# Cross-attention and expert FFN on one core: the rows' normalisation of the first attention moved from POOL to DVE

### What does this kernel compute?

```python
x = x + xattn(ctx, layernorm(x))          # 64 examples, 64 rows of x and 64 of ctx each, width 128
x = x + ffn(layernorm(x))                 # self-attention with 16 heads, then 8 experts, one for each row

def xattn(x, latents, ...):               # first attention: 8 heads of 64
    xn = layer_norm(x, gamma_x, beta_x)   # (x - mean) * rsqrt(var + eps) * gamma + beta
    ln = layer_norm(latents, gamma_l, beta_l)
    q = ln @ Wq
    k_x, v_x = split(xn @ Wkv)            # k_x is then turned by rope
    k_l, v_l = split(ln @ Wkv)
    attn = softmax(q @ concat(rope(k_x), k_l).T / sqrt(64))
    return (attn @ concat(v_x, v_l)) @ Wo
```

### Which lines change?

`ln_apply` moves from POOL's program to DVE's, with the same operands. On POOL it stood in slot 0 behind `normalise`; on DVE it stands in slot 1, behind the residual. Its semaphores are the same, except that the no-operation ahead of it (`apart`) is gone. POOL keeps the scale (`ln_scale`) and the gain and offset (`ln_gain`, `ln_offset`, slot 2).

```diff
@@ POOL
-            def ln_apply(g, par):
-                pool.wait_ge(sc_ready, g + 1)
-                wait(pool, kvT_psum, g - 1)
-                wait(pool, kvu_ready, g - 1)
-                apart(pool)
-                for b in range(GB):
-                    last = pool.tensor_scalar(group(kvn[par], b), group(kvraw[par], b), mv[par][:, 2 * b:2 * b + 1],
-                                              sc[par][:, b:b + 1], ALU.subtract, ALU.mult)
-                last.then_inc(z_ready, 1)
...
-                if jj == 0 and valid(g + 2, GROUPS):
-                    ln_apply(g + 2, j // GB)
@@ DVE
+            def ln_apply(g, par):
+                dve.wait_ge(sc_ready, g + 1)
+                wait(dve, kvT_psum, g - 1)
+                wait(dve, kvu_ready, g - 1)
+                for b in range(GB):
+                    last = dve.tensor_scalar(group(kvn[par], b), group(kvraw[par], b), mv[par][:, 2 * b:2 * b + 1],
+                                             sc[par][:, b:b + 1], ALU.subtract, ALU.mult)
+                last.then_inc(z_ready, 1)
...
                 if j % 2 == 1 and valid(t_of(i, j, 3), TILES):
                     residual(t_of(i, j, 3))
+                if jj == 1 and valid(g + 2, GROUPS):
+                    ln_apply(g + 2, par)
```

### What does the profiler show before the change?

How to read it: one execution, slowest core, us unless ns; L and a number is a source line. 1 busy time by engine, 2 the same in 40 slices (tenths; PEclk the granted TensorE clock), 3 DMA queues, 4 the chain that set the end, 5 groups by cost and what they waited for, 6 DMA issues and landing times.

```text
span 671.1 us, 17581 instructions
## 1 busy us (share of the span) xinstructions
PE 580.0 (86%) x5605; PEld 456.1 (68%) x5605; DVE 407.7 (61%) x1084; ACT 382.0 (57%) x1113; POOL 442.4 (66%) x600
## 2 busy tenths in 40 slices
PE   2689999999999999999789999899899959988890
PEld 2467777777777777778545676676666745888780
DVE  1465667656655666556225888788888653555450
ACT  1256676666666776667515766567676522555450
POOL 5667666777676667773255667679896573666663
PEclk9989999999999999999998999799999678999996
DMA  4402456655444558990000000000001012222220
GB/s 173 172 17 78 200 158 165 165 165 154 125 123 116 140 165 237 276 251 1 1 0 2 2 2 2 1 26 18 28 24 34 26 70 90 81 84 77 75 68 8
DMA packets 46340, 60.44 MB, mean 90 GB/s; under 512 B 2612, under 2 KB 41783, under 8 KB 45760
## 3 DMA queue, kind: packets, MB, share of 16 engines
q1 hardware_dynamic: 43488, 53.26, 27.5%
q0 software_dynamic: 2784, 6.32, 2.7%
HBM read 18.26 MB, written 41.77 MB: 89 GB/s over the span
## 4 chain that ended last, share of the span: by engine, by line
PE 49%; DVE 14%; POOL 14%; issue 11%; DMA 7%; ACT 1%; POOLq 0%; DVEq 0%; SPq 0%; ACTq 0%
PE bank L1164 9%; DMA out<-qbd_all,ids 6%; DVE rs L865 6%; POOL kvn L498 6%; PE bank L1223 6%; PE bank L1214 5%; PE bank L1204 4%; PE bank L1316 4%; PE bank L1302 4%; PE bank L1292 4%; PE bank L1346 3%; PE bank L1195 3%; POOL out L646 2%; POOL pr L524 2%; POOL qbd_all L640 1%
## 5 line engine op out<-in xcount | busy, mean ns | idle before, releaser
L524 POOL TENSOR_TENSOR pr<-pr,rsum 128x512 f32<-128x512 f32 x64 | 66.7, 1043 | 63.4 <-DVE rsum L873 63.4
L1164 PE MATMUL bank<-kvT,pw 128*128 128x256 f32 x384 | 102.9, 394 | 2.1 <-ACT qbd_all L675 1.4
L667 ACT ACTIVATE pr<-bank,nmax 128x128 f32<-128x128 f32 x256 | 91.5, 390 | 3.1 <-DVE nmax L850 3.1
L865 DVE TENSOR_TENSOR rs<-bank,cst 32x512 f32<-32x512 f32 x128 | 87.9, 687 | 2.3
L850 DVE TENSOR_REDUCE nmax<-bank 128x4 f32<-128x512 f32 x64 | 41.2, 686 | 75.8 <-PE bank L1195 75.8
L686 ACT ACTIVATE prT<-bank 128x512 f32<-128x512 f32 x64 | 38.2, 597 | 75.4 <-PE bank L1204 75.4
L1164 PEld LDWEIGHTS bank<-kvT,pw 128*128 128x128 f32 x384 | 70.9, 198 | 11.5 <-ACT qbd_all L675 2.5
L1214 PE MATMUL bank<-prT,kvu 128*128 128x256 f32 x256 | 71.8, 403 | 3.5 <-ACT prT L686 3.5
L1223 PEld LDWEIGHTS bank<-wvo,uT 128*128 128x128 f32 x512 | 59.6, 191 | 11.9 <-ACT uT L695 11.9
L1223 PE MATMUL bank<-wvo,uT 128*128 128x128 f32 x512 | 65.7, 281 | 2.2 <-ACT uT L695 2.2
L498 POOL TENSOR_SCALAR kvn<-kvraw,mv,sc 128x128 f32<-128x128 f32 x64 | 50.1, 797 | 24.5 <-DVE kvu L845 24.2
(11 more groups left out here) (141 smaller groups left out, 1318.5 us busy)
## 6 DMA issues: line engine op xcount, KB each, us to landing
sorted_rows<-fillb SPq DMA_DIRECT2D x14, 2441.5 KB, 11.8
kvraw<-kv_rows SPq DMA_DIRECT2D x16, 256.0 KB, 2.9
qbd_all<-sorted_rows SPq DMA_DIRECT2D x27, 128.5 KB, 2.1
x<-x_tiles SPq DMA_DIRECT2D x1, 2048.0 KB, 8.0
w1s<-moe_w SPq DMA_DIRECT2D x1, 2048.0 KB, 7.7
w2s<-moe_w SPq DMA_DIRECT2D x1, 2048.0 KB, 13.2
kk_all<-sorted_rows SPq DMA_DIRECT2D x12, 128.5 KB, 2.1
rowb<-rows SPq DMA_DIRECT2D x1, 1024.0 KB, 7.1
```

The source lines that it names most:

```text
L524: pool.tensor_tensor(pv, pv, rsum[q][:, 0:PAIRS].rearrange("p (a k) -> p a k", k=1) .to_broadcast([P, PAIRS, P]), ALU.mult).then_inc(p_nor ...
L667: last = act.activation(pr[q][:, p * P:(p + 1) * P], bS[q][:, p * P:(p + 1) * P], ACT.Exp, bias=nmax[q][:, p:p + 1], accum_out=esum[q][:, ...
L865: last = dve.tensor_tensor(blocks(rs)[to], blocks(bK)[frm], cst[frm, C_SIN:C_SIN + S].rearrange("p (b k) -> p b k", b=1).to_broadcast([32, ...
L1164: last = pe.matmul(out[:, a * GB * S:(a + 1) * GB * S], w[:, p * P:(p + 1) * P], kv.rearrange("p (b k) -> p b k", b=GB)[:, :, first:first ...
```

### What were the times without the change?

| | before |
|---|---|
| time, median of 3 runs | 671.55 us (670.42 to 676.94) |
| the profiled execution | 672.88 us, span 671.1 us |
| busy, share of the span: PE / PEld | 86% / 68% |
| DVE / ACT / POOL | 61% / 57% / 66% |
| the chain that ended last: PE, DVE, POOL, issue | 49%, 14%, 14%, 11% |
| POOL kvn L498 (`ln_apply`) in that chain | 6% |
| L498 on POOL, 64 operations | 50.1 us busy, 797 ns each |
| L524 on POOL (`normalise`), 64 operations | 66.7 us busy, 1043 ns each |

### What happened to the run time?

Run time went down by 4.1%.

| | before | after |
|---|---|---|
| time, median | 671.59 us (670.42 to 676.94, 4 runs) | 645.09 us (643.26 to 646.25, 4 runs) |
| ratio of the two, 95% interval | | 0.9588 (0.9530 to 0.9646) |
| the profiled execution | 672.88 us, span 671.1 us | 646.25 us, span 644.1 us |
| first scores of the first attention, start | 33.6 us | 32.5 us |
| its last output multiplications, start | 339.8 us | 316.5 us |

The kernel is 4.1% faster. The ratio given is not the quotient of the two medians, which is 0.9606. Of the 27.0 us between the two spans, 1.1 us come ahead of the first scores, 22.2 us between the first scores and the last outputs of the first attention, 3.0 us in the second stage and 0.7 us behind it.

What follows compares the result with a forecast made beforehand. PE was taken to bound the first attention, pausing only for POOL's normalise; 671.55 - 23.4 = 648.2 us, with about 1 us allowed for small new pauses, gave 649 us, range 645 to 656.

Steps and rivals of the forecast that it cites:

- PE's wait for POOL's normalise: First attention, slot 2 transposes: 23.4 us in 15 waits, 1.53 us in one group, claimed to go completely.
- POOL's order: In POOL's program, ln_apply waits for DVE's copy and holds POOL 3.13 us, so normalise runs only at 196.39.
- no second wait takes its place: First attention: no new wait expected, since ACT's and DVE's work of the half group shifts earlier with the transposes.
- the four operations: ln_apply's four passes on DVE: estimated under 1.2 us from a 0.29 us residual, fitting a 2.58 us idle stretch.
- The sum: Whole kernel: 671.55 - 23.4 = 648.2 us, with about 1 us allowed for new pauses, said as 649 us.
- small new pauses: Allowance of about 1 us added to 648.2 us in the forecast of the whole kernel's time.
- The ways to slower: Clock loss for PE or slow DVE operations, about 678 or 660 us; slower by over 1% had chance 0.02.
- a granted clock of 0.9 for PE without pauses: First attention: a group would take 19.5 us, 0.4 us more in each of 15 groups, about 678 us in all.
- DVE as slow as POOL: DVE needing POOL's 3.13 us for ln_apply: half of the gain would go, about 660 us.
- row maxima late by 0.8 us: On DVE in the first attention: the delay, 0.8 us or so, if ln_apply took POOL's 3.13 us there.

### Why was the prediction right in its mechanism and short in its sum?

**The main cause, as foreseen: PE no longer waits for POOL.** The prediction said that PE's wait for POOL's normalise is what the change takes away. In the loop of the first attention PE is busy without pause except where its transposes waited for a normalise that stood behind POOL's 3.13 us of row work: 23.4 us in 15 waits. After the change 2.1 us in one wait are left, at the first tile, and the time from the first scores to the last outputs fell by 22.2 us, from 306.2 to 284.0. With only a hold of the same length put back on POOL, and DVE still doing the rows, the wait was 23.5 us again and the kernel took 669.8 us, where the kernel before took 675.71 on that chip, a second one. At like granted clocks the two are 0.1 to 2.5 us of span apart, so POOL's order is nearly all of the gain.

**That no second wait takes its place: right, but with no margin left on DVE.** The prediction put the four operations at under 1.2 us, from a residual pass of 0.29 us, in an idle stretch of 2.58 us. That holds with POOL idle: the first four of the kernel take 1.11 us. In the loop they take 2.70 us, because two of them are stretched to 0.96 and 1.30 us while POOL runs a two-input operation; alone one takes 0.33 us. What failed in this step is its reason, that four passes of about 0.3 us fit. That it cost no time is partly luck: in one group PE's scores end at 182.54 us and the row maxima start at 182.61, as long behind them as before the change (195.95 and 196.02 us). With POOL's rope addition held back on the second chip the four take 1.73 us, DVE idles 0.93 us and the kernel takes 646.5 us, no faster.

**The sum: short by some 4 us.** 649 us was forecast, in a range of 645 to 656, and the median is 645.09 us, on the lower edge. By the ratio of 0.9588 it would be 643.9 us (0.9588 x 671.59), just outside. The step that failed is "671.55 - 23.4 = 648.2; I allow about 1 us for small new pauses": it took everything but PE's waits in the loop as unchanged, without a reason. Inside the attention it was right to 0.4 us: from the first scores to the last outputs 22.2 us went, against 22.6 in the sum, whose allowance of 1 us stood in for a wait of 2.1 us that stayed at the first tile. What it put at nothing is the rest of the 27.0 us between the two spans:

- The start: 1.1 us. The attention's start hangs on the rows of the first groups. PE's first transposes of the rows, which waited for POOL until 18.52 us, start at 17.42 us and no longer wait for POOL. Of the 1.1 us 0.26 are that PE's first operand landed earlier (11.87 us instead of 12.13), and the change has no known part in that.
- The second stage: 3.0 us, with the same code. Its last 259 matmuls ran in 38.5 us at a granted clock of 0.79 instead of 41.5 us at 0.71, with the same 7.7 us of idle time.
- Behind it: 0.7 us, at a clock of 0.95 in both. No cause is shown.

**How much of the second stage's part belongs to the change is open.** Runs of the kernel before differ by more than this with their mean granted clock: on the second chip one at 0.967 had a span of 666.9 us, two at 0.957 of 673.9 and 676.1 us. The kernel after had spans of 644.1 and 643.9 us at 0.967, so at an equal clock the difference is 22.8 to 23.0 us, across two chips. On the second chip alone, the change with the rope addition held back had 643.5 and 645.3 us at 0.966, 21.6 to 23.4 us less than the kernel before at 0.967. The forecast gain was 22.6 us. But the second stage took 217.6 and 216.0 us in the profiles of the two kernels with the change whose attention runs free, and 220.6 to 222.7 us in four others (before, POOL held, ln_apply at the end of slot 1, everything reordered on POOL). One profile of each can't tell a cause from chance, and no run was made for it.

**The engine or the order?** The prediction put the wait down to POOL's order. With all work left on POOL and every normalise put ahead of the rows' work, the kernel took 655.86 us, a ratio of 0.9688 (0.9627 to 0.9748) against 0.9588 for the change, and its attention ended 16.9 us earlier, against 23.3 us for the change. From the first scores to the last outputs it took 287.8 us, which is 18.4 of the 22.2 us. With ln_apply only put later on POOL the wait moved to the next normalise (19.5 us in 15 waits) and the kernel took 671.07 us, a ratio of 0.9956 that its interval does not set apart from 1. So most of the gain is to be had by order. The rest inside the attention, of which 3.5 us are PE's waits for a rope addition that the new order had put behind gain and offset, came here only with the 3.1 us off POOL; no run tried whether another order on POOL gives it too.

**The ways to slower did not come.** The prediction named a granted clock of 0.9 for PE without pauses, and DVE as slow as POOL. The granted clock's slices are 9 tenths or more from the fourth to the end of the attention, as before (each has one 8, in the third), and a group took 17.51 us. DVE came near to the second, with 2.70 us where POOL took 3.13, and stayed within its idle time. The price named for it, row maxima late by 0.8 us, was too high by the prediction's own rows: 3.13 us behind the residual's end at 193.43 is 196.56 us, 0.5 us behind 196.02.

### What carries over to other kernels?

Read what a move is worth from the wait of the engine that sets the pace, here 23.4 us of PE's, not from the 50.1 us of work that moves; then ask what the emptied engine would do next, and whether that ends before it is needed. Before moving work to another engine, try to put on its own engine what others wait for ahead of what nobody waits for: here that gave 16.9 of 23.3 us, but a half step of it gave nothing, as the wait moved to the next slot. Size a DVE operation between two SBUF tiles by its neighbours on POOL too, and keep idle time behind it for the stretch by each operation of POOL that it meets, here 1.6 us by two.

### What did the runs show of the hardware that was not expected?

- A subtract-and-multiply of 128x128 f32 on DVE, SBUF to SBUF, took 0.33 us alone and 0.96 or 1.30 us when POOL had a two-input operation in flight: the one issued 0.16 us behind POOL's normalise of 1.04 us ended 0.08 us behind it, and the next ended 0.07 us behind POOL's rope addition. With the rope addition held back the second was no longer stretched. POOL's operations kept their length, 1.04 and 1.27 us, as before the change. The Trainium skill, in "SBUF — State Buffer", section "Who interferes with whom", has a DVE operation in a mode that uses both ports contend with POOL for a shared pair of ports, where "the other **fully blocks**". For two-input operations of POOL this trace agrees, with the ends above; which mode DVE was in, no run here shows.
- Beside POOL's subtract-and-multiply operations of 0.79 us (four in 3.16 us) the four of DVE took 1.19 us in all, against 1.11 us with POOL idle. The first took 0.37 us and ended long before the operation of POOL that it had started 0.14 us behind, so for this kind of operation the measurement shows no full block. Why the kinds differ is not shown.
- Of DVE's other work in the loop the reciprocals, the rope products from PSUM and the row maxima from PSUM had the same length before and after (0.18, 0.69 and 0.68 us).
- The same 259 matmuls at the end of the second stage took 33.84 us of PE's busy time at a granted clock of 0.71 and 30.83 us at 0.79.
